# The mixed blocks of L for tiles 2 to 10 turned by VectorE from small shifted loads, with h and W multiplied in pairs and new orders

### What does this kernel compute?

```python
h = relu(layernorm(x))                      # x: 1354 x 64
def laplacian(A): dinv = 1 / sqrt(sum(A, -1)); return A * dinv[:, None] * dinv[None, :]
S = laplacian(adj)                          # adj: 1354 x 1354, sparse, positive, float32
t = sigmoid(theta)                          # two values
S = I + S * t[0] + (S @ S) * t[1]
S = laplacian(S)
S = S * (rank in each row of S < 4)         # the four largest of a row are kept
out = x + (S @ h) @ W.T + b
```

### What was edited?

- Mixed blocks: for tiles 2 to 10 nine loads of 32 rows x (4 groups x 10 to 32 values) lay the columns 1280 to 1353 down at the places that the mixed blocks want, in a zeroed area of the row stage. VectorE turns the 128x256 area into LT (turn_mix), and no longer copies the columns twice (again_ready). TensorE transposes nothing for them; ScalarE scales them in place.
- h and W: two node tiles of h are turned at once and multiplied by a block-diagonal copy of W (6 products instead of 11).
- Orders: the stage loads wait for mix_turned instead of T_made; tile 7 is loaded ahead of the third vector; VectorE prepares L of tiles 5 to 9 earlier between its other work; some of ScalarE's steps change places.
- Last tile: its chunks are the columns 330 to 841, 842 to 1353 and 0 to 329 in this order, so that the diagonal is added at the second; the chosen columns go on in parts of 2, 5 and 4 blocks; 13 products that nothing reads are issued ahead of the last transposes.
- Head: GpSimd makes the identity first, ScalarE takes the exponential of theta ahead of the first row sum, 8 products that nothing reads instead of 6 at the start.

The core of the diff (zeroing of the area, semaphores' declarations and the head's small moves are left out):

```diff
...
+    CH_LAST = [(MAIN - 950, MAIN - 438), (MAIN - 438, N), (0, MAIN - 950)]
+    CHOSEN = [range(0, 2), range(2, 7), range(7, NT)]
...
-        hT = prod[0:F, 2, :]
-        WT_sb = b_bc[0:F, :]
+        PAIRS = (NT + 1) // 2
+        hT = prod[:, 2, 0:PAIRS * P]
+        WT_twice = prod[:, 2, PAIRS * P:(PAIRS + 1) * P]
+        W_twice = prod[:, 2, (PAIRS + 1) * P:(PAIRS + 2) * P]
...
             if m < LATE:
-                return 16 * (1 + (GROUPS + 1) * (m // 2))
-            return 16 * ((GROUPS + 1) * (m - LATE + 1) + (GROUPS if m == FULL else 0))
+                return 16 * (1 + GROUPS * (m // 2))
+            return 16 * (GROUPS * (m - LATE + 1) + (GROUPS if m == FULL else 0))
+        def mix_count(m):
+            return 16 * (len(MIX_RUNS) * (m // 2) + (len(MIX_RUNS) if m == FULL else 0))
+        MIX_RUNS = [(0, 0, 0, 32, 0), (0, 1, 0, 32, 32), (0, 2, 0, 10, 64), (0, 2, 10, 22, 0), (0, 3, 0, 32, 22),
+                    (1, 0, 0, 20, 54), (1, 0, 20, 12, 0), (1, 1, 0, 32, 12), (1, 2, 0, 30, 44)]
...
-        slots = [prod[:, i, :] for i in (4, 3, 5, 0, 1)] + [V[:, 0:N]]
+        slots = [prod[:, i, :] for i in (4, 3, 5, 1, 0)] + [V[:, 0:N]]
...
+            def load_mix(m):
+                for t, a, i, count, col in MIX_RUNS:
+                    area = row_stage[a * G:(a + 1) * G, m % 2, MAIN + t * P:MAIN + (t + 1) * P].rearrange(
+                        "p (b i) -> p b i", b=GROUPS)[:, :, i:i + count]
+                    cols = slice(MAIN + col, MAIN + col + count)
+                    if m < FULL:
+                        tile = adj[0:MAIN, :].rearrange("(b j k) n -> k j b n", b=GROUPS, j=G)[m]
+                        sp.dma_start(area, tile[:, :, cols]).then_inc(mix_in[m % 2], 16)
...
-            sp.wait_ge(T_made, T_count(1))
+            sp.wait_ge(T_made, NC + 1)
+            sp.wait_ge(stage_cleared, 2)
             load_stage(2, stage_in[0])
             store_vector(0)
             broadcast_vector(0)
+            load_mix(2)
             load_stage(3, stage_in[1])
+            load_mix(3)
             for n in range(MV1, MV2):
                 load_stream(n)
                 if n == MV1 + 3:
-                    sp.wait_ge(T_made, T_count(2))
+                    sp.wait_ge(mix_turned, 1)
                     load_stage(4, stage_in[0])
-            sp.wait_ge(T_made, T_count(3))
+                if n == MV1 + 5:
+                    load_mix(4)
+            sp.wait_ge(mix_turned, 2)
             load_stage(5, stage_in[1])
+            load_mix(5)
             store_vector(1)
             broadcast_vector(1)
             for n in range(MV2, len(loads)):
                 load_stream(n)
                 if n == MV2 + 3:
-                    sp.wait_ge(T_made, T_count(4))
+                    sp.wait_ge(mix_turned, 3)
                     load_stage(6, stage_in[0])
+                    load_mix(6)
+            sp.wait_ge(mix_turned, 4)
+            load_stage(LATE, late_stage_in)
+            load_mix(LATE)
             store_vector(2)
             broadcast_vector(2)
-            sp.wait_ge(T_made, T_count(5))
-            load_stage(LATE, late_stage_in)
             for m in range(LATE + 1, NT):
                 sp.wait_ge(late_stage_in, stage_count(m - 1))
-                sp.wait_ge(T_made, T_count(m - 2))
+                sp.wait_ge(mix_turned, m - 3)
                 load_stage(m, late_stage_in)
+                load_mix(m)
...
-            def scale_mixed(bank):
+            def scale_mixed():
                 for k in (MIX, MIX + 1):
-                    ins = nc.scalar.activation(LT[0:lanes(k), k * P:(k + 1) * P],
-                                               T[0:lanes(k), bank, (k - MIX) * P:(k - MIX + 1) * P],
-                                               ACT.Copy, scale=s[0:lanes(k), k:k + 1])
+                    block = LT[0:lanes(k), k * P:(k + 1) * P]
+                    ins = nc.scalar.activation(block, block, ACT.Copy, scale=s[0:lanes(k), k:k + 1])
                 return ins
             def scale_turned(m):
                 act.wait_ge(LT_turned, m - 1)
-                scale_main(LT).then_inc(main_scaled, 1)
-            def scale_transposed(m, p):
-                act.wait_ge(T_made, T_count(m))
-                scale_mixed(p).then_inc(LT_scaled, 1)
+                scale_main(LT)
+                act.wait_ge(mix_turned, m - 1)
+                scale_mixed().then_inc(main_scaled, 1)
...
+            act.wait_ge(mv_done, 1)
             copy_product(1, 1, 1)
...
-            scale_transposed(5, 1)
+            high_tile(5, 1)
+            scale_turned(6)
...
-                act.wait_ge(LT_turned, m)
-                scale_main(LT).then_inc(main_scaled, 1)
+                scale_turned(m + 1)
                 act.wait_ge(slot_freed, m - (XR - 1))
                 copy_product(m - 1, 1 - p, (m - 1) % XR)
-                scale_transposed(m + 1, 1 - p)
                 high_tile(m + 1, 1 - p)
...
-                v.tensor_copy(row_stage_flat[:, bass.ds(p * NS + N, 2 * LAST)].rearrange("p (a q) -> p a q", a=2),
-                              row_stage_flat[:, bass.ds(p * NS + MAIN, LAST)].unsqueeze(1).to_broadcast([P, 2, LAST])
-                              ).then_inc(again_ready, 1)
+            def turn_mix(m, p):
+                dve.wait_ge(mix_in[m % 2], mix_count(m))
+                v.transpose(LT[:, MIX * P:NP].rearrange("p (t b j) -> p t b j", b=GROUPS, j=G),
+                            row_stage_flat[:, bass.ds(p * STAGE + MAIN, 2 * P)].rearrange("p (t b i) -> p t b i", b=GROUPS, i=G)
+                            ).then_inc(mix_turned, 1)
...
                 turn_tile(m, p, LT)
+                turn_mix(m, p)
...
-            times_vector(0, yv, 0, 1)
             dve.wait_ge(LT2_scaled, 1)
             v.tensor_tensor(LT2[:, 2 * P:3 * P], LT2[:, 2 * P:3 * P], t0_ident[:, :], ALU.add).then_inc(LT_ready, 1)
+            times_vector(0, yv, 0, 1)
+            low_L2(0)
             times_vector(0, yv, 1, 2)
-            for c in range(NC):
-                low_L2(c)
+            low_L2(1)
+            low_L2(2)
             dve.wait_ge(Llo_ready, NC)
             turn_tile(3, 1, LT)
-            times_vector(0, yv, 2, 6)
+            turn_mix(3, 1)
+            times_vector(0, yv, 2, 4)
             add_diagonal(3)
-            times_vector(0, yv, 6, 9)
+            times_vector(0, yv, 4, 6)
             low_L(3, 1)
             turn_next(4, 0)
-            times_vector(0, yv, 9, NT)
+            times_vector(0, yv, 6, NT)
             dve.wait_ge(mv_done, NT)
             v.tensor_tensor(tmp[:, :], s[:, 0:NT], yv[:, :], ALU.mult).then_inc(rs_step, 1)
             dve.wait_ge(rs_step, 6)
             turn_next(5, 1)
             times_vector(1, zv, 0, 5)
             add_diagonal(5)
-            times_vector(1, zv, 5, NT)
+            times_vector(1, zv, 5, 8)
+            low_L(5, 1)
+            turn_next(6, 0)
+            times_vector(1, zv, 8, NT)
...
-            low_L(5, 1)
-            turn_next(6, 0)
-            dve.wait_ge(rs_step, 15)
-            dve.wait_ge(vec_in, 48)
...
+            next_L(6)
+            dve.wait_ge(rs_step, 15)
+            dve.wait_ge(vec_in, 48)
             rank(0)
             rank(1)
-            next_L(6)
+            next_L(7)
             rank(2)
             rank(3)
-            next_L(7)
+            next_L(8)
             rank(4)
             rank(5)
-            next_L(8)
+            next_L(9)
             rank(6)
-            next_L(9)
             rank(7)
             next_L(10)
...
-            for n, (c0, c1) in enumerate(CH):
+            for n, (c0, c1) in enumerate(CH_LAST):
                 dve.wait_ge(tail_chunk, n + 1)
-                v.tensor_tensor(V[0:LAST, c0:c1], U[r % 2][0:LAST, c0:c1], vec_bc[0:LAST, c0:c1],
+                v.tensor_tensor(V[0:LAST, c0:c1], U[r % 2][0:LAST, n * 512:n * 512 + c1 - c0], vec_bc[0:LAST, c0:c1],
                                 ALU.mult).then_inc(slot_freed, 1)
                 if n == 0:
                     add_terms(r - 2)
                 if n == 1:
                     dve.wait_ge(slot_freed, r + 3)
-                    v.max(top2[0:LAST, 0:8], V[0:LAST, 0:c1]).then_inc(top_ready, 1)
+                    v.scalar_tensor_tensor(V[0:LAST, r * P:N], ident[0:LAST, 0:LAST], diag[0:LAST, r:r + 1],
+                                           V[0:LAST, r * P:N], ALU.mult, ALU.add).then_inc(V_ready, 1)
+                    dve.wait_ge(V_ready, r + 1)
+                    v.max(top2[0:LAST, 0:8], V[0:LAST, CH_LAST[0][0]:N]).then_inc(top_ready, 1)
                     add_terms(r - 1)
             dve.wait_ge(slot_freed, r + 4)
-            v.scalar_tensor_tensor(V[0:LAST, r * P:N], ident[0:LAST, 0:LAST], diag[0:LAST, r:r + 1],
-                                   V[0:LAST, r * P:N], ALU.mult, ALU.add).then_inc(V_ready, 1)
-            dve.wait_ge(V_ready, r + 1)
-            v.max(top2[0:LAST, 8:16], V[0:LAST, CH[-1][0]:N]).then_inc(top_ready, 1)
```

(116 more changed lines are left out.)

25 lines of the change are left out of this document (6 added, 19 removed).

### Where does the old version spend its time?

One profiled execution on the slowest core, in us unless ns is written; L12 is line 12 of the kernel. 1 busy time (PEld: TensorE's weight loads), 2 busy tenths in 40 slices (PEclk: granted clock), 3 DMA queues, 4 the chain that ended last, 5 costly groups with the idle time before them and its releaser, 6 DMA issues. The chain is left out here.

```text
span 254.6 us, 3315 instructions
## 1 busy us (share of the span) xinstructions
PE 240.5 (94%) x1191; PEld 202.6 (80%) x1191; DVE 188.1 (74%) x306; ACT 91.0 (36%) x193; POOL 58.1 (23%) x68
## 2 busy tenths in 40 slices
PE   5989999979999999999799999999999999999936
PEld 5968888868789889889588988988978978966825
DVE  0595979979759699538797998899797959266470
ACT  3594895476512740302332340260272450020001
POOL 2000005600001200000007616707615141503200
PEclk9999999999998999999999999999999999999985
DMA  5978714731997229960650040020020000000010
GB/s 197 420 248 288 162 32 127 203 97 29 344 356 208 75 70 302 285 209 1 189 143 21 21 109 21 15 69 15 15 65 11 11 10 10 14 7 8 15 51 3
DMA packets 14426, 28.49 MB, mean 112 GB/s; under 512 B 5423, under 2 KB 9830, under 8 KB 14414
## 3 DMA queue, kind: packets, MB, share of 16 engines
q1 hardware_dynamic: 13022, 26.69, 34.0%
q0 software_dynamic: 1392, 1.66, 2.6%
HBM read 27.63 MB, written 0.71 MB: 111 GB/s over the span
## 5 line engine op out<-in xcount | busy, mean ns | idle before, releaser
L972 PE MATMUL U<-A_hi,L_lo 128*128 128x512 f32 (+3 forms) x321 | 120.1, 374 | 4.0 <-ACT prod L530 1.5
L973 PE MATMUL U<-A_lo,L_hi 128*128 128x512 f32 (+3 forms) x321 | 118.7, 370 | 0.0
L974 PE MATMUL U<-A_hi,L_hi 128*128 128x512 f32 (+3 forms) x321 | 118.6, 370 | 0.0
L972 PEld LDWEIGHTS U<-A_hi,L_lo 128*128 128x128 f32 (+1 forms) x321 | 59.8, 186 | 15.1 <-ACT prod L530 1.8
L974 PEld LDWEIGHTS U<-A_hi,L_hi 128*128 128x128 f32 (+1 forms) x321 | 59.6, 186 | 10.6
L973 PEld LDWEIGHTS U<-A_lo,L_hi 128*128 128x128 f32 (+1 forms) x321 | 59.7, 186 | 10.0
L420 POOL DMA_INDIRECT scrap<-g_scratch,scrap x20 | 22.5, 1123 | 81.6 <-DVE scrap L869 77.0
L463 ACT ACTIVATE LT<-LT,s 128x128 f32<-128x128 f32 x80 | 24.3, 389 | 36.4 <-DVE LT L692 36.4
L791 DVE CUSTOM_DVE_ANT_0 prod<-prod,vec_bc 128x1354 f32<-128x1354 f32 (+1 forms) x15 | 24.7, 1645 | 7.8 <-DMA prod<-in_adj_dram 6.8
L420 POOL DMA_INDIRECT h<-g_scratch,scrap x20 | 22.6, 1131 | 25.0 <-DVE scrap L869 20.1
L522 ACT ACTIVATE L_hi<-LT 128x1536 fp32r<-128x1536 f32 x8 | 11.9, 1487 | 32.3 <-DVE LT L741 31.5
(11 more groups left out here) (147 smaller groups left out, 198.4 us busy)
## 6 DMA issues: line engine op xcount, KB each, us to landing
prod<-in_adj_dram SPq DMA_DIRECT2D x19, 677.0 KB, 6.4
row_stage<-in_adj_dram SPq DMA_DIRECT2D x32, 160.0 KB, 5.3
vec_bc<-vec_scratch SPq DMA_DIRECT2D x3, 677.0 KB, 4.3
row_stage<-in_adj_dram SPq DMA_DIRECT2D x2, 677.0 KB, 5.0
V<-in_adj_dram SPq DMA_DIRECT2D x2, 677.0 KB
prod<-in_adj_dram SPq DMA_DIRECT2D x2, 338.5 KB
V<-in_adj_dram SPq DMA_DIRECT2D x1, 338.5 KB
y_out<-in_x_dram SPq DMA_DIRECT2D x1, 320.0 KB
```

The lines of the kernel that those rows point to most:

```text
L972: mm.matmul(o, lo, A_hi[:, k, c0:c1], start=(k == 0), stop=False)
L973: mm.matmul(o, hi, A_lo[:, k, c0:c1], start=False, stop=False)
L974: return mm.matmul(o, hi, A_hi[:, k, c0:c1], start=False, stop=False)
```

### How fast was the old version?

| | |
|---|---|
| time, median of 3 runs | 256.57 us (256.38 to 260.86) |
| profiled execution, its time | 256.39 us |
| its span in the trace | 254.6 us |
| busy: TensorE products | 240.5 us (94%) |
| busy: VectorE | 188.1 us (74%) |
| busy: ScalarE | 91.0 us (36%) |
| busy: GpSimd | 58.1 us (23%) |
| DMA | 14426 packets, 28.49 MB |
| of them under 512 B | 5423 |

### What happened to the run time?

Faster: a run takes 5.6% less time than it did.

The changed kernel takes 243.06 us (median of 4 runs, 242.86 to 243.95). The ratio to the four is 0.944, with a 95% interval of 0.934 to 0.954. The profiled execution took 243.16 us, its span is 241.0 us against 254.6, so 13.6 us less.

The account below looks back on a forecast made before the run. The prediction took TensorE to bound the kernel; savings of 2.1, 1.2, 0.6, 0.8, 1.2 and 0.8 us summed to 6.7 us. Expecting most small-load delay to be hidden, it forecast 250.0 us, range 246.5 to 255.5 us.

Parts of the forecast that it names:

- TensorE bounds the kernel: From 73 to 115 us TensorE is busy throughout, so what counts is what leaves its stream.
- Earlier preparation of L removes some short waits: In the middle, preparing L earlier may remove some of TensorE's few short waits, 0.8 us.
- The mixed pairs cost 0.23 us each: On TensorE, the two transposes of a mixed pair cost 0.23 us; nine pairs leaving its stream save 2.1 us.
- h and W in pairs: On TensorE, 6 products for 11 save 1.2 us, and transposing h in pairs 0.6 us.
- Fuller products give back 0.8 us of clock: After h times W the granted clock is 0.92, some 1.7 us lost; fuller products may return half, 0.8 us.
- The end saves 1.2 us: From 243 us on, filler products, the diagonal off the chain and a smaller first part save 1.2 us together.
- The small loads: On the DMA queue, 1152 more packets per tile at 0.106 us each, up to 7.6 us of all 16 engines.
- The bad case of 262 us: Two tiles' small loads delay streamed rows and the next L by twice 7.6 us; gain gone; slower by over 2%: 0.08.

Follow-up runs that it names:

- the four: The kernel before, unchanged, in the four runs measured beside the changed kernel: 258.37 us, in two groups at 256.4 to 256.6 and 260.2 to 260.9 us.

### Why the kernel became 13.5 us faster, and where the forecast of 6.7 us went wrong

The main cause is an order, not a removed operation. TensorE multiplies one row tile of L after the other, and L of each tile is made ready by VectorE and ScalarE. In the kernel before, L of tile 5 was finished behind VectorE's row sums and ScalarE's square root, at about 122.5 us, however early TensorE was. TensorE was done with tile 4 at 121.1 us and started tile 5 at 122.5. With h and W multiplied in pairs and nothing else changed it was done at 119.6 us and started at 122.8. In the changed kernel, with L of tile 5 finished behind the row sums and the square root again (and the turn of tile 6 behind it, as it was), it was done at 113.7 us and started at 121.7. That one move taken back brings the changed kernel from 243.06 to 254.37 us: TensorE waits 7.8 us for L and then runs in part at half clock.

The same kind of gate stood behind it at tile 6 (with L of tile 5 early but L of tile 6 as before, TensorE waited 2.7 us there and the kernel took 256.57 us, no gain), and one at tile 3, which only the paired products uncovered (a wait of 1.4 us). With VectorE's orders around L from tile 5 on and two small moves ahead of tile 2, and nothing taken from TensorE, the kernel before falls from 256.13 to 251.06 us; with the paired products alone it gains nothing (257.68 us against 256.9). So these orders are worth some 5 us by themselves, and together with the earlier L of tile 3 they let the other parts, some 8 us, reach the end. That tile 3's order was needed is read from the times in the traces (in the kernel with the other orders alone its L was ready at 75.6 us, and the changed kernel's TensorE came for it at 73.8); it was not tried by itself.

Point by point:

- TensorE bounds the kernel. Right as far as it goes, but it isn't the whole bound: TensorE was busy throughout from 73 to 115 us, and yet time saved there alone was lost at 121 us, where it waited only 1.3 us in the profile. The small wait was the sign that another chain ended just behind TensorE's.
- Earlier preparation of L removes some short waits, 0.8 us. This is the step that failed: the forecast priced the new orders at the waits they remove. The waits ahead of products with L went from 4.0 to 0.2 us, and the orders alone gave 5.1 us (5.7 in the traces): the waits before block 2 and before tile 5 with the slower products behind them, the waits of two transposes, and a stretch at half clock of 1.5 us. Most of one more such wait, 1.1 us before tile 2, went with the earlier L_lo of its first piece, as the traces show; it wasn't tried alone.
- The mixed pairs cost 0.23 us each, 2.1 us in all. Right: putting unread transposes into eight tiles of the changed kernel moved its last product by 1.90 us, 0.22 us a pair in seven of the tiles. The Trainium skill, in "VectorE: DVE Perf Modes", section "The three transpose paths", says that VectorE turns blocks of 32x32 only and no full 128x128. No run here tries a larger block; this kernel works within that rule: DMA lays the blocks down at their places, and VectorE turns the 128x256 area in 0.44 us, off TensorE's path.
- h and W in pairs, 1.8 us. Right in size: the products now take 1.64 us where they took 2.58, and tile 2's second and third chunk show 1.8 us less beside the other effects. Alone, none of it reached the end.
- Fuller products give back 0.8 us of clock. The time came back in full, 1.5 us (the last chunk of tile 2 with the narrow products took 9.17 us before and 7.62 with VectorE's orders alone), but the reason was wrong: with the orders alone the 22 narrow products ran as before, and the granted clock stayed 1.00. TensorE's work up to there differed only in its waits, of which the one of 1.2 us before block 2 was gone, and so in its times. Which of them decides isn't shown.
- The end saves 1.2 us. It saved 2.2 us; without the 13 filler products it was 1.1.
- The head was left out of the sum, with no reason given. In the trace the first product of L and A starts at 9.50 us instead of 10.36, with the exponential ahead of the row sum and more fillers. These 0.9 us are not shown to be the change: four traces with the new head have this start at 8.97, 9.39, 9.50 and 10.69 us, four with the old one at 9.72 to 10.40.
- The small loads could cost up to 7.6 us of all engines per tile. Far too high: the mean packet moves 2 KB, and an added one of 40 to 128 bytes took about 0.01 us, an estimate from the queue's shares in the two traces. The 1152 small packets of a tile are 0.7 us of 16 engines. The DMA share from 94 to 115 us did rise to 0.95, but VectorE's row sums ended at 117.3 us in both kernels; VectorE waited 3.5 us for the small loads of tile 4, until 76.1 us, but TensorE came for that tile only at 93.6. The forecast of the time did not subtract this cost, but the range above 250 us rested on it. (The bad case of 262 us does not follow from its own terms either: twice 7.6 us on top of 250 are 265.)

The 13.6 us of span add up: orders alone 5.7 (254.6 to 248.9), mixed pairs 2.1, h and W 1.8, head 0.9, the wait before tile 2 1.1, the end 2.2; the sum is 13.8, within the reading of the traces. The forecast's 6.7 us had the mixed pairs and h and W at these sizes. Of the 7.1 us that it lacks, 5.2 are waits and clock (0.8 and 0.8 forecast, 6.8 found), 1.0 the end and 0.9 the head.

### What carries over to other kernels?

A short wait of the bounding engine on a slow chain is a gate, not a price: before summing what leaves that engine, ask when the chain would end if the engine came earlier. Ask it for every later tile as well, because behind an opened gate stands the next one. Look in the other engines' programs for work that the bounding engine needs next but that stands behind a wait for something else, and put it into that wait. Price small DMA packets from rows of small packets, never by the mean of a queue that moves large rows.

### What was not expected of the hardware?

Three waits of TensorE between its products were followed by products at half clock, and so cost more than their own length. Behind the wait of 7.8 us (L of tile 5 late in the changed kernel) the half clock cost 2.6 us; behind one of 3.0 us (paired products alone) and one of 2.7 us (L of tile 5 early, L of tile 6 as before) it cost 1.6 us each. Behind the waits of 1.2 to 1.5 us in the kernel before none followed at once; there the clock fell at 75.4 us, where TensorE had not waited since 55.3, behind the 22 narrow products of h and W, and it did not fall there with the same products once VectorE's orders were changed. The two rates are seen in the distance of products of 330 columns, 0.152 and 0.275 us. The Trainium skill, "TensorE: Matmul & The Clock Gate", Part 1, gives back-to-back products N / 1.2 GHz at the low rate and N / 2.4 GHz + 2.5 ns at the full one, which is worked out to an estimate of 0.275 and 0.140 us here: the trace agrees at the low one and is 0.012 us slower at the full one.

The times of the kernels in which TensorE waits for L behind tile 2 spread: the kernel before took 254.2 to 260.9 us, and the one with L of tile 5 early and L of tile 6 as before 255.2 to 261.3. Those without such a wait hardly do: with all orders from tile 5 on 251.04 to 251.22 us, the changed kernel 242.9 to 244.0. Why is not shown.
